# Out projection of an attention block in three fp32r products instead of one fp32 product

## The diff under test

The out weights are loaded once the queries have been projected and the row numbers found, into memory that held the inputs of those steps. ScalarE turns them into a high part in rounds 11 to 14, GpSimd takes the difference into the low part, between its preparations of the low-rank weights. The list of GpSimd is put in another order. ScalarE's copy of the attention output is now its high part, and VectorE adds a low part in rounds 10, 14, 18 and 20. The out projection multiplies high by high, low weights by high, and high weights by low. The rows of x for the last addition are loaded behind the weights of step 8.

```diff
+TURNED_ROUNDS, OUT_ROUNDS = [10, 14, 18, 20], [11, 12, 13, 14]
...
-        oS = sm_("oS", [P, KD, T])
+        oS = [sm_(f"oS{p}", [P, KD, T], F32R) for p in "HL"]
...
-            sp.dma_start(xo[:], x_own.rearrange("(t p) d -> p t d", p=P)).then_inc(xo_in, 16)
+            sp.wait_ge(q_ready, TT)
+            sp.wait_ge(new_idx, 2)
+            sp.dma_start(wo_raw[:], wo).then_inc(wo_in, 16)
...
-            sp.dma_start(wo_raw[:], wo).then_inc(wo_in, 16)
             for j in range(EARLY, SLOTS):
                 load_step(j)
+            sp.dma_start(xo[:], x_own.rearrange("(t p) d -> p t d", p=P)).then_inc(xo_in, 16)
...
+            pool.wait_ge(lora_l, UP_B)
+            for c in range(KD):
+                pool.wait_ge(wo_high_ready, c + 1)
+                nc.gpsimd.tensor_tensor(wo_low[:, c, :], wo_raw[:, c, :], wo_high[:, c, :].bitcast(F32), ALU.subtract).then_inc(wo_low_ready, 1)
...
-            for j in range(PREP - 2):
+            weight_low(0)
+            pool.wait_ge(ffn_dma, 16)
+            pool.wait_ge(upA_high, 16)
+            first_stack_low(upA, C_UPA, KD)
+            pool.wait_ge(low_up, 1)
+            weight_low(1)
+            pool.wait_ge(dnA_high, 16)
+            pool.wait_ge(lora_l, UP_B + 1)
+            first_stack_low(dnA, C_DNA, HT)
+            for j in range(2, PREP - 2):
                 weight_low(j)
...
+            def out_weights_high(c):
+                act.wait_ge(wo_in, 16)
+                nc.scalar.activation(wo_high[:, c, :], wo_raw[:, c, :], ACT.Copy).then_inc(wo_high_ready, 1)
...
+                if i in OUT_ROUNDS:
+                    out_weights_high(OUT_ROUNDS.index(i))
...
+            def turned_low(i):
+                t, half = i // 2, i % 2
+                at = slice(t * P, t * P + P)
+                dve.wait_ge(o_out, i + 1)
+                nc.vector.tensor_tensor(oS[1][:, 2 * half:2 * half + 2, at], turned_out(i).rearrange("p (c q) -> p c q", c=2),
+                                        oS[0][:, 2 * half:2 * half + 2, at].bitcast(F32), ALU.subtract).then_inc(o_low, 1)
...
+                if i in TURNED_ROUNDS:
+                    turned_low(TURNED_ROUNDS.index(i))
                 if i in LOW_ROUNDS:
                     weight_low(LOW_ROUNDS.index(i))
...
             def project_out(half, i):
-                pairs = [(wo_raw[:, c, i * P:i * P + P], oS[:, c, :]) for c in (2 * half, 2 * half + 1)]
-                mm = products(op_bank[i][:, 0:T], pairs, half == 0, half == 1)
+                chunks = (2 * half, 2 * half + 1)
+                if half == 1 and i == 0:
+                    pe.wait_ge(wo_low_ready, KD)
+                w_high, w_low = [[w[:, c, i * P:i * P + P] for c in chunks] for w in (wo_high, wo_low)]
+                o_high, o_rest = [[o[:, c, :] for c in chunks] for o in oS]
+                products(op_bank[i][:, 0:T], zip(w_high, o_high), half == 0, False)
+                if half == 0 and i == 0:
+                    pe.wait_ge(wo_low_ready, 2)
+                products(op_bank[i][:, 0:T], zip(w_low, o_high), False, False)
+                if i == 0:
+                    pe.wait_ge(o_low, HALVES - 1 + half)
+                mm = products(op_bank[i][:, 0:T], list(zip(w_high, o_rest)), False, half == 1)
...
-            pe.wait_ge(wo_in, 16)
             pe.wait_ge(o_out, HALVES - 1)
+            pe.wait_ge(wo_high_ready, 2)
```

More of the change, by code:

```diff
@@ L156, in build @@
         xT_raw, wq_raw = sp_("xT_raw", [P, KD, T]), sp_("wq_raw", [P, KD, D])
+        found = sp_("found", [P, 2, NBLK])
+        spread = sp_("spread", [P, 2 * CAND])
+        slots_i, apart = sp_("slots_i", [P, NBLK], I32), sp_("apart", [P, P + B], I32)
         e = ExitStack()
@@ L185, in build @@
         base_f = sp_("base_f", [P, 1])
-        slots_i, apart = sp_("slots_i", [P, NBLK], I32), sp_("apart", [P, P + B], I32)
-        found = sp_("found", [P, 2, NBLK])
-        spread = sp_("spread", [P, 2 * CAND])
         cand = sp_("cand", [P, 2 * CAND])
@@ L200, in sm_ @@
             return sb(name, shape, dt, mid)
+        e = ExitStack()
+        wo_raw = sb("wo_raw", [P, KD, D], F32, e)
+        e.close()
+        wo_low = sm_("wo_low", [P, KD, D], F32R)
+        wo_high = sm_("wo_high", [P, KD, D], F32R)
         o_rows = [sm_(f"o_rows{i}", [P, HH * HD]) for i in range(HALVES)]
-        oS = sm_("oS", [P, KD, T])
+        oS = [sm_(f"oS{p}", [P, KD, T], F32R) for p in "HL"]
         slots += [weight_slot(j, mid) for j in range(EARLY, SLOTS)]
-        wo_raw = sm_("wo_raw", [P, KD, D])
         mid.close()
@@ L228, in build @@
             sem(n) for n in ("sc_ready", "sc_free", "scales_turned", "exp_ready", "pT_ready", "pt_act", "pt_dve", "pv_ready")]
-        rden_ready, on_ready, oT_ready, o_out = [sem(n) for n in ("rden_ready", "on_ready", "oT_ready", "o_out")]
+        rden_ready, on_ready, oT_ready, o_out, o_low = [sem(n) for n in ("rden_ready", "on_ready", "oT_ready", "o_out", "o_low")]
+        wo_high_ready, wo_low_ready = sem("wo_high_ready"), sem("wo_low_ready")
         op_ready, x1h, x1l = [sem(n) for n in ("op_ready", "x1h", "x1l")]
@@ L436, in _, with first_stack_low @@
                                         ALU.subtract).then_inc(lora_l, 1)
[L437 to L443, removed]
+            pool.wait_ge(lora_l, UP_B)
+            for c in range(KD):
+                pool.wait_ge(wo_high_ready, c + 1)
+                nc.gpsimd.tensor_tensor(wo_low[:, c, :], wo_raw[:, c, :], wo_high[:, c, :].bitcast(F32), ALU.subtract).then_inc(wo_low_ready, 1)
+            def first_stack_low(w, col, n):
                 src = ffn[:, col:col + n * LR].rearrange("p (j r) -> p j r", r=LR).unsqueeze(2).to_broadcast([P, n, COPIES, LR])
@@ L577, in o_copy @@
                 act.wait_ge(oT_ready, i + 1)
-                nc.scalar.activation(oS[:, 2 * half:2 * half + 2, t * P:t * P + P], turned_out(i).rearrange("p (c q) -> p c q", c=2),
+                nc.scalar.activation(oS[0][:, 2 * half:2 * half + 2, t * P:t * P + P], turned_out(i).rearrange("p (c q) -> p c q", c=2),
                                      ACT.Copy).then_inc(o_out, 1)
+            def out_weights_high(c):
+                act.wait_ge(wo_in, 16)
+                nc.scalar.activation(wo_high[:, c, :], wo_raw[:, c, :], ACT.Copy).then_inc(wo_high_ready, 1)
             def weight_high(j, half):
@@ L992, in products @@
             def products(dst, pairs, first=True, last=True):
+                pairs = list(pairs)
                 for i, (w, m) in enumerate(pairs):
@@ L1128, in values @@
                 if n % HH == 0 and i >= 2:
-                    pe.wait_ge(o_out, i - 1)
+                    pe.wait_ge(o_low, i - 1)
                 if n == 0:
```

## The computation

```
o  = softmax(mask(q @ k.T * SCALE)) @ v      # 256 x 512
x1 = o @ Wo.T                                # 256 x 512, the out projection
y1 = x1 @ w_up   + b_up   + x1 @ up_a @ up_b # 256 x 2048
x2 = relu(y1)
y  = x + x2 @ w_down + b_down + x2 @ dn_a @ dn_b
w  = (int - 7.5) * scale                     # up and down weights, in blocks of 64
```

## The kernel as it stood

| | value |
|---|---|
| time, median of 3 runs | 125.55 us (124.48 to 125.75) |
| the profiled execution's own time | 125.43 us |
| its span, slowest core | 123.6 us (cores 121.9 to 123.6) |
| TensorE busy | 116.8 us, 95% |
| VectorE busy | 103.5 us, 84% |
| ScalarE busy | 64.9 us, 52% |
| GpSimd busy | 65.3 us, 53% |
| granted clock, dies 0 and 1 | 1.000 and 0.999 |
| chain that ended last, TensorE's share | 73% |
| ScalarE, high part of a 128x512 piece | 631 ns mean, 32 times |
| GpSimd, low part of a 128x512 piece | 1335 ns mean, 16 times |
| load of the out weights, 1024 KB, issued at 47.5 us | 8.4 us to landing |

### One profiled run, no edit

The page is one execution under the profiler, slowest core; times in us unless marked ns, Lnnn a source line. Parts: engine busy times, 40 slices in busy tenths (PEclk is TensorE's granted clock), DMA queues, the critical chain, the costliest instruction groups (busy, mean ns, idle before and its releaser), DMA issues.

```text
span 123.6 us, 2236 instructions; the slowest of 8 cores (121.9 to 123.6 us)
## 1 busy us (share of the span) xinstructions
PE 116.8 (95%) x752; PEld 99.7 (81%) x752; DVE 103.5 (84%) x237; ACT 64.9 (52%) x192; POOL 65.3 (53%) x71
## 2 busy tenths in 40 slices
PE   6899959997999999999999999999999999999990
PEld 6884428885688888889988999999999999988860
DVE  1799559899989676999898879999999999999032
ACT  4010359998587696878833547444444144451000
POOL 3304672888999926996791443333333846531000
PEclk9999999999999999999999999999999999999999
DMA  4899778459999299999960000455455400000004
GB/s 87 190 292 315 221 158 211 152 114 216 337 298 324 74 286 234 347 311 318 323 266 3 0 0 5 162 176 163 142 172 180 174 27 0 0 0 5 0 0 170
DMA packets 6295, 19.94 MB, mean 161 GB/s; under 512 B 747, under 2 KB 1515, under 8 KB 5867
## 3 DMA queue, kind: packets, MB, share of 16 engines
q1 hardware_dynamic: 4972, 15.79, 41.2%
q0 software_dynamic: 1024, 3.80, 11.5%
q10 hardware_dynamic: 288, 0.22, 0.6%
HBM read 19.28 MB, written 0.52 MB: 160 GB/s over the span
## 4 chain that ended last, share of the span: by engine, by line
PE 73%; DMA 10%; POOL 5%; DVE 3%; SPq 2%; ACT 2%; issue 1%; DVEq 0%; POOLq 0%
PE bank L994 48%; DMA wkv_raw<-wkv 10%; PE bank L1139 8%; PE bank L1121 5%; PE bank L1109 5%; PE bank L1011 3%; POOL rstd L367 2%; PE bank L1205 2%; POOL km L374 1%; SPq L293 1%; POOL rope_S L401 1%; DVE xgTL L738 1%; PE bank L1062 1%; ACT xgTH L505 1%; ACT sq L498 1%
## 5 line engine op out<-in xcount | busy, mean ns | idle before, releaser
L452 POOL TENSOR_TENSOR low<-full,high 128x512 fp32r<-128x512 f32 x16 | 21.3, 1335 | 27.6 <-ACT high L583 27.6
L583 ACT ACTIVATE high<-full 128x512 fp32r<-128x512 f32 x32 | 19.5, 631 | 22.4 <-DVE full L927 22.4
L932 DVE TENSOR_TENSOR low<-full,high 128x512 fp32r<-128x512 f32 x16 | 23.9, 1494 | 0.0
L994 PE MATMUL bank<-x1H,high 128*128 128x256 f32 x64 | 18.4, 287 | 0.0
L994 PE MATMUL bank<-x1H,low 128*128 128x256 f32 x64 | 18.0, 281 | 0.0
L994 PE MATMUL bank<-x1L,high 128*128 128x256 f32 x64 | 17.9, 280 | 0.0
L927 DVE SCALAR_TENSOR_TENSOR full<-int,s_up 128x512 f32<-128x512 int32 x16 | 15.8, 986 | 0.0
L994 PEld LDWEIGHTS bank<-x1H,high 128*128 128x128 f32 x64 | 12.1, 189 | 1.0 <-POOL low L452 0.5
L994 PE MATMUL bank<-high,x2H 128*128 128x512 f32 x32 | 12.6, 395 | 0.0
L994 PE MATMUL bank<-high,x2L 128*128 128x512 f32 x32 | 12.6, 394 | 0.0
L994 PE MATMUL bank<-low,x2H 128*128 128x512 f32 x32 | 12.6, 393 | 0.0
(11 more groups left out here) (175 smaller groups left out, 278.5 us busy)
## 6 DMA issues: line engine op xcount, KB each, us to landing
int<-w_steps SPq DMA_DIRECT2D x16, 512.0 KB, 10.6
wkv_raw<-wkv SPq DMA_DIRECT2D x2, 512.0 KB, 11.4
s_up<-s_up_in SPq DMA_DIRECT2D x1, 1024.0 KB, 9.6
upB<-up_b POOLq DMA_DIRECT2D x1, 1024.0 KB, 7.8
wo_raw<-wo SPq DMA_DIRECT2D x1, 1024.0 KB, 8.4
dnA<-dn_a POOLq DMA_DIRECT2D x1, 768.0 KB, 10.3
xT_raw<-xT SPq DMA_DIRECT2D x2, 256.0 KB, 5.1
wq_raw<-wq SPq DMA_DIRECT2D x2, 256.0 KB, 7.1
```

The costliest lines, as they stand in the source:

```text
L452: nc.gpsimd.tensor_tensor(low_w, full_w, high_w.bitcast(F32), ALU.subtract).then_inc(low_up, 1)
L583: nc.scalar.activation(half_of(slots[j % SLOTS][HIGH], half), half_of(slots[j % SLOTS][FULL], half), ACT.Copy).then_inc(high, 1)
L932: nc.vector.tensor_tensor(low_w, full_w, high_w.bitcast(F32), ALU.subtract).then_inc(low_dn, 1)
L994: mm = nc.tensor.matmul(dst, w, m, start=(first and i == 0), stop=(last and i == len(pairs) - 1))
```

## Timing with the edit

Slower: a run takes 2.3% more time than it did.

The changed kernel takes 128.31 us (median of 4 runs, 127.85 to 138.37) against 125.65 us; the ratio is 1.0231, with a 95% interval of 1.0154 to 1.0308: it is slower, by 2.3% or about 2.9 us.

A forecast was written before the change was run, and what follows sets the result against it. TensorE was taken to set the time if its inputs come in time; VectorE's lateness costs 1.4 us, less some 0.4, net +1.0 us with the 1.1 us saving already inside: 126.5 us, range 124.5 to 127.8.

The forecast's parts named there:

- The saving: Out projection on TensorE: 48 fp32r passes take 5.7 us where 32 fp32 passes take about 6.8, saving 1.1 us.
- ScalarE's four copies: High copies of out weights, rounds 11 to 14, 0.63 us each: ahead of head 14's exponential, TensorE waits about 0.5 us.
- The low part of the attention output: VectorE's last such part, behind the piece starting at 62.54 us: done about 66 us, TensorE wants it at 64.9.
- The last low part of x1: VectorE, behind two more slowed pieces: ends about 70.6 us instead of 69.1, so first up projection ends about 1.4 us later.
- partial slowdown: VectorE's pieces while GpSimd works: if slowed only in part, some 0.4 us comes off the 1.4 us delay.

## Afterwards

### Why the prediction was wrong

The main cause of the measured outcome: the change fills GpSimd almost without a gap from 55 to 70 us and moves the longest of its operations in this stretch, the low part of dnA, a stack of low-rank weights (2.31 us), from 55 us to 64 us. VectorE's weight pieces wait for GpSimd's operations there, and the low parts that TensorE needs for the out projection and for the first feed-forward product stand behind those pieces. With GpSimd's list alone put back as before, the kernel took 125.73 us instead of 128.31, a ratio to the kernel before of 0.9998 (0.9963 to 1.0034) instead of 1.0231, although VectorE's and ScalarE's added work stayed. The nine weight pieces of VectorE in this stretch sum to 13.6 us in the changed kernel and to 10.7 us with GpSimd's list put back.

The forecast was 126.5 us, within 1% of before, with a range up to 127.8. The time lies above both. Step by step:

- The saving: 48 fp32r matmuls at 0.12 us for 32 passes at 0.22 us, 1.1 us. The spacing is the one measured. But the saving reaches the end only where VectorE is in time; with the low parts of the out weights and of the attention output both left out and GpSimd's order put back the kernel took 125.22 us, a gain of some 0.4 us whose interval (0.9931 to 1.0007) just holds no change.
- ScalarE's four copies, forecast to make TensorE wait about 0.5 us: TensorE waited 0.3 us for an exponential. It waited another 0.2 us for a VectorE copy of transposed weights, which is not ScalarE's. By the starts more was lost: the out projection began at 62.2 us instead of 60.9, of which 0.25 us is this core's later start of attention. With GpSimd's list put back three of the eight cores were still 0.8 to 1.2 us late by the same comparison with the slowest core of before, and five about 0.2 us. Which of the added pieces makes this was not separated.
- The low part of the attention output, forecast to be done at 66 us where TensorE wants it at 64.9: it was done at 67.5 us on the profiled core, 1.5 us later than forecast. TensorE waited 1.2 us for it, about what the forecast gives, but only because TensorE itself came to it at 66.4 us.
- The last low part of x1, forecast at 70.6 us instead of 69.1: it ended at 71.9. This is the term that failed. It was sized at 1.5 us and measured 2.8 us, and the forecast even took 0.4 us off for a partial slowdown. The miss lies ahead of the last low part of the attention output: from there to the last x1 the forecast has 4.6 us and the trace 4.4. The VectorE piece in front of that low part was taken to last the 1.75 us that slow pieces took before and took 2.34, since a piece costs what is left of the GpSimd operation it meets plus some 0.55 us, and it met the low part of dnA. That piece also started 2.3 us later than before (0.25 us of it again the later start of attention), at 64.85 us instead of 62.54, where the forecast's 66 us leaves about 1.3 us: the pieces at 55.26 and 59.17 us took 1.58 and 1.81 us, against 0.98 and 0.68 before. The order of GpSimd's list was no term of the forecast. In the kernel before, the order alone gave 126.06 us, 1.0042 (1.0000 to 1.0083). In the changed kernel with the low parts of the out weights left out it is worth about 2.0 us (1.0156 with the new order, 0.9998 with the old).
- VectorE's four added pieces are needed for the loss too: without them the kernel took 127.49 us, 1.0138 (1.0016 to 1.0259), an interval that overlaps that of the changed kernel, but seven of the eight profiled cores were back at the spans of the kernel before. The parts do not add up to the whole by themselves, since either removal leaves slack that the other then uses.
- That VectorE's list is what passes most of the delay on was shown with all work kept: with the last low part of the attention output moved up one place and one weight piece moved behind the low parts of x1 the kernel took 126.67 us, 1.0088 (1.0059 to 1.0116).

What the Trainium skill says of this, in "SBUF — State Buffer", section "SBUF: two separate sides": VectorE and GpSimd share one pair of ports as an exclusive lock, and of a VectorE operation with two SBUF inputs and a GpSimd operation that reads SBUF the one that starts first has the pair for its whole length, while the other is blocked. The trace agrees: the pieces with both inputs in SBUF end about 0.54 us after the GpSimd operation they meet, and the low parts that read one input from a PSUM bank take 0.41 us in the same stretch; with GpSimd's list put back, one such piece took 0.41 us with GpSimd idle (57.28 us) and one 0.41 us with it busy (65.42 us).

What stays open: how the loss divides between the parts. The time is that of the slowest core, and it lost more than the others: over the runs that the ratios use the median span of all cores rose from 122.6 to 124.0 us and the median of the slowest from 123.8 to 126.0. Without VectorE's added pieces the median core was at 122.9 us and the slowest at 125.2, so the slowest core's time understates what those pieces cost a typical core. In that run's profile one core's load for GpSimd's low-rank weights came late, GpSimd stood idle 3.89 us for it, and that core ended at 125.2 us with the others at 122.1 to 123.6. In the changed kernel such a late load does not mark the slowest core: the core with the longest idle time for it, 2.15 us, was the fastest, at 123.5 us, and what sets the cores apart is in the main when attention starts (32.8 to 35.3 us, and 33.2 to 35.1 in the kernel before). Why the starts differ was not tried. Nor was the slowdown of VectorE measured apart from this kernel.

### What to carry to other kernels

Ahead of giving GpSimd more to do, or another order, list the VectorE operations with two SBUF inputs that will run at the same time and stand ahead of something the critical engine needs; price each by the length of the GpSimd operation it can meet, not by an average. The same GpSimd work is cheap where VectorE has idle time behind it and is paid in full where VectorE runs back to back into a hand-over. Small pieces for the critical engine belong ahead of preparation work in an in-order list, and a long GpSimd operation belongs in a stretch where VectorE reads from PSUM: here such pieces took 0.41 us with GpSimd busy or idle.

### What the hardware showed that was not expected

A GpSimd operation does not slow a VectorE piece in proportion; it holds it to its end. Pieces of one shape took 0.68, 1.33, 1.81 and 2.34 us, by what GpSimd was in the midst of. GpSimd is held back in turn: its 128x512 low part took 1.72 us at 60.41 and 66.60 us in the changed kernel, where a VectorE piece that had waited took its turn just as it began, and 1.29 us at 63.09 us, where none had.
